# One norm's reciprocal root in eight VectorE operations instead of ten

### Which function is being tuned?

```python
x = x + norm(attention(norm(x)))       # 16 heads, causal, with a slope per head
x = x + norm(linear(norm(x)))          # one 256x256 weight and a pooled term
x = x + norm(linear_attention(norm(x)))  # has a norm of its own before its last weight
x = x + norm(experts(norm(x)))         # a shared expert plus the best 8 of 64

def norm(x):                           # over the 256 numbers of each row
    m, v = mean(x), var(x)
    return (x - m) / sqrt(v + 1e-05)
```

### What was edited?

`rsqrt` keeps the guess. The first step becomes one of third order: with z the product of the variance and the squared root, the root is multiplied by z^2 - 10/3 z + 5, which is 8/3 of the third-order factor (15 - 10 z + 3 z^2)/8. The factor 3/8 (`CUBIC`) is not multiplied in at once but put into the constants of the one Newton step that follows. That is four operations and three operations behind the guess, eight in all, instead of ten. The two step counts follow: one root less two per batch of attention, seven roots less two each in post. Nothing else changes; the operations remain on VectorE and remain in order.

```diff
--- before.py
+++ after.py
@@ -36,8 +36,9 @@
 
 
 
-ATT_STEPS, POST_STEPS = 19, 178
+ATT_STEPS, POST_STEPS = 17, 164
 RSQRT_GUESS = float(0x5F3759DF)
+CUBIC = 3 / 8
 
 
 def slope(h):
@@ -875,13 +876,21 @@
 
                 r_, n_, v_ = (x_[:, tiles[0]:tiles[1]] for x_ in (rstd, newton, vare))
                 did(v.tensor_scalar(r_.bitcast(U32), v_.bitcast(U32), -0.5, RSQRT_GUESS, ALU.mult, ALU.add))
-                for _ in range(3):
-                    in_order()
-                    did(v.tensor_tensor(n_, r_, r_, ALU.mult))
-                    in_order()
-                    did(v.scalar_tensor_tensor(out=n_, in0=n_, scalar=-0.5, in1=v_, op0=ALU.mult, op1=ALU.mult))
-                    in_order()
-                    did(v.scalar_tensor_tensor(out=r_, in0=n_, scalar=1.5, in1=r_, op0=ALU.add, op1=ALU.mult))
+                in_order()
+                did(v.tensor_tensor(n_, r_, r_, ALU.mult))
+                in_order()
+                did(v.tensor_tensor(n_, n_, v_, ALU.mult))
+                in_order()
+                did(v.scalar_tensor_tensor(out=n_, in0=n_, scalar=-10 / 3, in1=n_, op0=ALU.add, op1=ALU.mult))
+                in_order()
+                did(v.scalar_tensor_tensor(out=r_, in0=n_, scalar=5.0, in1=r_, op0=ALU.add, op1=ALU.mult))
+                in_order()
+                did(v.tensor_tensor(n_, r_, r_, ALU.mult))
+                in_order()
+                did(v.scalar_tensor_tensor(out=n_, in0=n_, scalar=-0.5 * CUBIC ** 3, in1=v_, op0=ALU.mult,
+                                           op1=ALU.mult))
+                in_order()
+                did(v.scalar_tensor_tensor(out=r_, in0=n_, scalar=1.5 * CUBIC, in1=r_, op0=ALU.add, op1=ALU.mult))
                 in_order()
 
             def x_norm(i, part):
```

### What did one profiled run look like?

How to read it: one execution, slowest core, us unless ns; L and a number is a source line. 1 busy time by engine, 2 the same in 40 slices (tenths; PEclk the granted TensorE clock), 3 DMA queues, 4 the chain that set the end, 5 groups by cost and what they waited for, 6 DMA issues and landing times.

```text
span 2278.5 us, 37541 instructions
## 1 busy us (share of the span) xinstructions
PE 2193.5 (96%) x11764; PEld 1623.5 (71%) x11764; DVE 1088.2 (48%) x4114; ACT 867.4 (38%) x2128; POOL 864.3 (38%) x959
## 2 busy tenths in 40 slices
PE   7999999999999999999999799989999999999997
PEld 3565665665666666666666556579999999999955
DVE  3526666666665756756755544212222222222236
ACT  4656546555545655645555311111111111111110
POOL 3325535526535534534545440502322222223322
PEclk9999999999999999999999899999999999999999
DMA  9200001000000000000000320147787878788651
GB/s 328 81 10 10 1 29 53 30 28 26 10 31 21 14 22 13 21 15 13 21 8 21 118 82 10 42 148 272 255 274 251 276 255 273 254 271 261 221 166 59
DMA packets 101598, 244.69 MB, mean 107 GB/s; under 512 B 22836, under 2 KB 78355, under 8 KB 93152
## 3 DMA queue, kind: packets, MB, share of 16 engines
q1 hardware_dynamic: 75360, 223.83, 26.9%
q0 software_dynamic: 26112, 19.55, 5.4%
HBM read 193.71 MB, written 87.91 MB: 124 GB/s over the span
## 4 chain that ended last, share of the span: by engine, by line
PE 82%; DVE 10%; issue 4%; ACT 2%; POOL 1%; DMA 0%; DVEq 0%; SPq 0%; POOLq 0%; ACTq 0%
PE bank L1711 18%; PE bank L1379 10%; PE bank L1724 9%; PE bank L1414 7%; PE bank L1390 5%; PE bank L1624 5%; PE bank L1404 4%; PE bank L1633 4%; PE bank L1362 3%; PE bank L1368 3%; PE bank L1354 2%; DVE stats L865 2%; ACT prob L674 2%; PE bank L1464 1%; PE bank L1456 1%
## 5 line engine op out<-in xcount | busy, mean ns | idle before, releaser
L585 POOL TENSOR_TENSOR prob<-prob,rsum 128x128 f32<-128x128 f32 (+3 forms) x512 | 371.8, 756 | 614.0 <-DVE rsum L941 614.0
L1711 PE MATMUL bank<-pT,big_w 128*128 128x160 f32 x3072 | 441.1, 301 | 0.7 <-DVE pT L1222 0.7
L1711 PEld LDWEIGHTS bank<-pT,big_w 128*128 128x128 f32 x3072 | 425.5, 191 | 1.1 <-issue 1.1
L1379 PE MATMUL bank<-kT,qpad 128*128 128x512 f32 (+3 forms) x1024 | 347.5, 443 | 21.8 <-DVE rawmax L931 20.6
L590 POOL DMA_INDIRECT disp<-send,slot x288 | 283.2, 983 | 202.7 <-DVE slot L1126 116.8
L931 DVE CUSTOM_DVE_ANT_0 prob<-bank,dist 128x512 f32<-128x512 f32 (+3 forms) x512 | 229.9, 487 | 192.0 <-PE bank L1379 157.9
L660 ACT ACTIVATE pT<-bank 128x512 f32<-128x512 f32 (+1 forms) x384 | 201.7, 526 | 240.4 <-PE bank L1390 232.2
L643 POOL DMA_INDIRECT acc<-qpad,token_e x64 | 99.1, 1549 | 506.7 <-ACT qpad L828 219.5
L674 ACT ACTIVATE prob<-prob,negmax 128x512 f32<-128x512 f32 (+3 forms) x512 | 280.4, 550 | 4.6 <-DVE negmax L937 3.0
L821 ACT ACTIVATE pT<-bank 128x480 f32<-128x480 f32 x128 | 73.0, 570 | 469.5 <-PE bank L1711 469.5
L1379 PEld LDWEIGHTS bank<-kT,qpad 128*128 128x128 f32 x1024 | 173.2, 194 | 104.6 <-DVE rawmax L931 36.4
(11 more groups left out here) (181 smaller groups left out, 2714.1 us busy)
## 6 DMA issues: line engine op xcount, KB each, us to landing
big_w<-ew SPq DMA_DIRECT2D x64, 1536.0 KB, 7.0
big_w<-ew SPq DMA_DIRECT2D x64, 768.0 KB, 5.5
disp<-send SPq DMA_DIRECT2D x1, 10272.0 KB, 35.9
xT<-disp SPq DMA_DIRECT2D x64, 160.5 KB, 5.2
disp<-send,slot POOLq DMA_INDIRECT x288
xs<-x SPq DMA_DIRECT2D x8, 512.0 KB, 3.8
x<-x SPq DMA_DIRECT2D x8, 512.0 KB, 3.8
x_d<-x SPq DMA_DIRECT2D x8, 512.0 KB
```

The source lines that it names most:

```text
L585: i = g.tensor_tensor(pr, pr, rsum[:, n, t:t + 1].to_broadcast([P, COLS[t]]), ALU.mult)
L1379: ins = mm(bank[S_BANKS[u]][:, col:col + COLS[t]], qpad[:, hp % 2, s, t * P:(t + 1) * P], kT[:, hp % 2, 0:COLS[t]], start=True, stop=True, ...
L1711: i = mm(bank[2 * half + 1 - part][:, q * CAP:(q + 1) * CAP], w1[:, c, f * P:(f + 1) * P], xbT[:, c], start=(c == 0), stop=(c == C - 1), s ...
```

### How fast was the old version?

| what | value |
|---|---|
| median of three runs | 2282.12 us (2282.05 to 2282.18) |
| profiled execution, its own time | 2280.29 us |
| profiled execution, span of its instructions | 2278.5 us |
| TensorE busy | 2193.5 us, 96% of the span |
| VectorE busy | 1088.2 us, 48% |
| ScalarE busy | 867.4 us, 38% |
| GpSimd busy | 864.3 us, 38% |
| loop over the batches | to about 1300 us |
| last batch's chain | to about 1500 us |
| experts | to about 2169 us |
| tail | to the end |

### What was expected?

TensorE, busy 96% of the span, bounds the kernel, so only its stalls behind VectorE's roots count. VectorE 11.27, clock 6.8 and tail clock 1.6 make 19.7 off the profiled 2280.29: 2260.6, taken as 2261, range 2256 to 2272.

### Did it help?

The kernel now needs 0.95% less time.

The changed kernel takes 2259.27 us in the median (2258.83 to 2259.98) against 2282.09 for the kernel before in the same session (2280.91 to 2282.18): a ratio of 0.9905 over the single runs, interval 0.9893 to 0.9917 (the two medians alone make 0.9900), and 22.8 us less. The forecast was 2261.0 in a range of 2256 to 2272.

The account below looks back on a forecast made before the run.

Parts of the forecast that it names:

- the first place: Loop step 3 (ffn_norm, x2_sum): seven TensorE stalls of 2.21 us shrink to about 1.82, 2.75 us off.
- the third place: Loop step 1 (wo_norm): five stalls of transposes waiting 0.98 us for GpSimd's products lose 0.39 each, 1.97 us off.
- the tail: Last hidden unit's gate products and last batch's two halves: six roots, 2.36 us, plus 1.6 from a spared half-clock stretch.
- Second place: Loop step 7 (l1o_norm, x3_sum): six stalls of 0.65 us lose only 0.24 each, ScalarE's exponentials taking over; 1.44 us off.
- The remaining roots count as nothing: Loop roots x1_norm, x2_norm, l1_norm, x3_norm and the next batch's end before TensorE asks: no gain.
- The clock: Half-clock stretches behind five of seven 2.2 us loop stalls, 1.70 us each; one stays, so 6.8 us off.
- Last pass: Last pass of the loop's kind: transposes at 1276.49 wait 4.38 us for GpSimd behind l1o_norm; 0.39 us off once.
- Chain: Hand-written chain of the last batch: three stalls with five roots (wo_norm, x1_norm among them) in their walks, 1.97 us off.
- Clock unmoved: Rival: shortened stalls in loop and tail still followed by half clock, only VectorE's 11.27 us gained, 2270.9; chance 0.25.
- Other waits take over: Rival: in the loop other waits also eat the first and third place, leaving 5.1 us off, 2277.0; chance 0.08.
- The change does not shorten the walks: Rival: the new operation forms cost more, 0.246 a step, so eight last as long as ten; 2282; chance 0.02.
- Slower by more stretches: Rival: stalls move to moments where the clock falls behind them, up to 27.2 us lost, 2298; chance 0.03.

Follow-up runs that it names:

- Experiment 1: Changed kernel with two more products, writing only scratch, behind the end of every root: 2280.73 us against 2281.40 for the kernel before, ratio 0.9998.
- experiment 7: Changed kernel with two more scratch products behind the root of l1_norm alone: 2260.74 us, ratio 0.9919.
- experiment 2: Kernel before with the eight-operation root in ffn_norm alone, every other root keeping ten operations: 2270.94 us, ratio 0.9957.
- experiments 3: Changed kernel with two more scratch products behind the root of ffn_norm alone: 2268.16 us, ratio 0.9946.
- experiment 4: Changed kernel with one more scratch product behind the root of ffn_norm alone: 2264.71 us, ratio 0.9923.
- 12: Kernel before with 34 small writes of constants on VectorE ahead of the first norm: 2284.74 us, ratio 1.0013.
- 8: Changed kernel without the separate epsilon addition ahead of every root, epsilon added inside the two products with the variance: 2245.01 us, ratio 0.9848.
- 9: Changed kernel with a five-operation root, a fitted quadratic without Newton step, and no separate epsilon addition: 2235.47 us, ratio 0.9805.

### Why was the prediction right, point by point?

**A root is worth two steps, 0.39 us.** Right to about a hundredth in the start, the first place, the third place and the tail. Experiment 1 gives it back with two steps of another kind. The 65 ns for an operation, which the prediction sets against the rows, is one line of a table in the Trainium skill ("VectorE: DVE Perf Modes", the section on the TRN2 errata). That section itself says that this line gives too little for a single operation, so the page and the measured 161 ns do not disagree there.

**First and third place.** 2.75 and 1.97 forecast, 2.73 and 1.95 found.

**Second place.** The step "only 0.24 is won" was mis-sized: the row lost 0.16 to 0.17 a round, since ScalarE's last exponential became the bound a little later than worked out (the reciprocal starts 0.11 behind its end, where I had allowed 0.03). The mechanism, ScalarE taking over, is in the row at 618.44.

**"The remaining roots count as nothing."** Wrong for l1_norm. It is worth 0.19 a round, 1.2 us in six rounds; experiment 7 shows it. The wait stands in the row of the weight loads, and the prediction looked at matmul rows only. With this the second place's 1.44 became 2.16.

**The clock.** Four of five stretches were to go, all five went: 8.35 instead of 6.8. That shorter stalls would keep the clock was right, and experiment 2 shows that the stall of the first place alone does it. The reason given, nothing under 1.92 was followed, holds over all runs (24 of 24 at 1.82 spared). What the prediction left open as "something besides length" is the moment, or what changes with it, as experiments 3, 4 and 12 show. What of the moment matters is not settled here. In the tail both stalls now keep the clock, as forecast.

**Last pass.** Forecast 0.39, found 0.67 and then a loss of 0.83: the half-clock stretch around its stalls of 3.3 to 3.4 us lasts 17.1 us (1255 to 1272) instead of 13.7 (1272 to 1286). The forecast's own range named these stalls, but with less half clock behind them, not more, and its sum did not carry them.

**Loop's return.** The loss of 0.71 was not foreseen. Experiment 1 shows that it isn't tied to the root.

**Chain and tail.** 1.97 and 3.96 forecast, 2.09 and 3.9 found.

**The median.** The sum was made against the profiled execution (2260.6) and taken over for the median, on the reading that the 1.83 us between the two in before are a stretch that the change takes too. After, the profiled execution and the median lie 0.18 apart (2259.45, 2259.27), which fits that reading and doesn't prove it. That executions of the kernel before differ in their half clock shows in its other runs, from 2276.04 us at a mean granted clock of 0.991 to 2287.76 at 0.987. The miss of the sum, 1.2 us, is small by luck, because its errors had both signs: 0.7 too little in the second place and l1_norm, 1.55 in the clock; 0.7 too much at the loop's return, 0.55 in the last pass. The same holds for a round without a stretch: 160.7 was forecast, 160.63 to 160.82 came, with 0.12 a round more won before the second place and 0.14 lost at the return.

**The rivals.** "Clock unmoved", 2270.9, was refuted by the windows. "Other waits take over" holds in the second place only. "The change does not shorten the walks" fell with the steps of 0.197. "Slower by more stretches" would have needed stretches behind the short stalls; none of 0.35 to 1.15 was followed in any kernel.

### What carries over to other kernels?

Price an operation by the place where it stands on the walk to the bound engine's stall, not by its number: two steps out of one root in seven rounds made nearly half the gain, and moving one addition behind the maximum that TensorE waits for made 9 us with the count unchanged. Read the waits of the weight loads along with those of the matmuls, and look at which VectorE operation ends exactly when GpSimd does. Where stalls of near 2 us recur, see what the granted clock does behind them: here 0.39 us off each of seven brought 8.35 us more.

### What had not been expected of the hardware

- A gap of 0.17 to 0.2 us between two VectorE instructions, in the same place of every round, moves when instructions are added far ahead of it: with 20 small writes at the start it went from between two BATCH_NORM_AGGREGATE (0.17) into a root (a step of 0.37); with 34 in the kernel after it stood behind the root (0.21). On the walk it costs 0.18 a round: 2.21 became 2.38, and 1.82 became 2.00. Over six rounds that is some 1 us between kernels that differ by a few instructions. Why the gap moves is not shown.
- TensorE's first matmuls of 512 columns start 0.85 us apart and later ones 0.43, while the column of the granted clock shows 1.00 over both. Over the first ones it has nothing to show: the trace's record of the granted clock begins at 19.21 us in after, and the views print 1.00 where it has no entry. In experiment 4 it begins at 23.72, in 8 at 23.41, in 9 at 22.63 and in 12 at 24.55, and in each kernel the distance halves there, as from 1.2 to 2.4 GHz. The four of L1377 took 1.96 us in before and after, but 3.74, 3.75, 3.60 and 3.45 in these four, which loses 1.5 to 1.8 us at the start:

```profile
20.12 1.96 PE L1377 MATMUL bank<-xT,big_w 128*128 128x512 f32 x4 [1.57 <-ACT qpad L668]
```

```profile
20.12 3.74 PE L1380 MATMUL bank<-xT,big_w 128*128 128x512 f32 x4 [1.57 <-ACT qpad L668]
```

  The first line is of after, the second of experiment 4. Both start at the same time behind the same idle time, so it isn't the start's moment in the span; why the clock rises later there stays open.
- At the loop's return VectorE stands idle without a wait that the profile shows, 3.49 us in one round of after, and TensorE's stall behind it varies between 0.21 and 0.55 from round to round with ten steps, with eight, and with an addition moved:

```profile
497.20 0.69 DVE L940 CUSTOM_DVE_ANT_0 prob<-bank,dist 128x512 f32<-128x512 f32 x1 [3.49 <-issue]
```
